# Turned features stored feature by feature, and tile 2's products placed among tile 1's layers

## What was changed

`turned` becomes [128, 32 features, 512 samples] in place of [128, 512 samples, 32 features]. All copies into it then write consecutive elements, where they wrote one element every 128 bytes. The products read a sample's columns one every 2,048 bytes, as weights and as the moving operand, where they read consecutive ones. In TensorE's program, tile 1's last three turns stand ahead of tile 0's products, tile 2's turns stand around tile 1's `turn_pairs`, and tile 2's four parts of products stand between tile 1's first-layer steps; VectorE and ScalarE follow that order with their copies. There are 16 warm-up matmuls at the start in place of 12, and in the tail two ahead of `turn_pairs(3)` in place of three, and none behind it in place of one.

```diff
@@ -57,9 +57,8 @@
 TRG = 4
 GROUPS = [[range(0, 4), range(4, 8), range(8, 12), range(12, COLD - 2), range(COLD - 2, COLD)]] * NTILES
 TRS = max(map(len, GROUPS))
-WARM_UP = 12
-KEEP_WARM = (0, 0, 0)
-KEEP_WARM_TAIL = (3, 1)
+WARM_UP = 16
+KEEP_WARM_TAIL = (2, 0)
 PARTS = 4
 
 
@@ -86,7 +85,7 @@
 
 TURN_ORDER = [("rows", 0, 0), ("bottom",), ("rows", 0, 1), ("rows", 0, 2), ("rows", 0, 3), ("rows", 0, 4),
               ("rows", 1, 0), ("rows", 1, 1), ("rows", 1, 2), ("rows", 1, 3), ("rows", 1, 4), ("rows", 2, 0),
-              ("pairs", 0), ("rows", 2, 1), ("pairs", 1), ("rows", 2, 2), ("rows", 2, 3), ("rows", 2, 4),
+              ("pairs", 0), ("rows", 2, 1), ("rows", 2, 2), ("rows", 2, 3), ("rows", 2, 4), ("pairs", 1),
               ("rows", 3, 0), ("pairs", 2), ("rows", 3, 1), ("rows", 3, 2), ("rows", 3, 3), ("rows", 3, 4), ("pairs", 3)]
 FILL = {what: u for u, what in enumerate(TURN_ORDER)}
 assert len(FILL) == sum(map(len, GROUPS)) + NTILES + 1
@@ -123,7 +122,7 @@
         lower = sb("lower", [128, 2, MOST, D], fp32r)
         onehot = sb("onehot", [128, SLOTS, 2, B], fp32r)
         gathered_sb = sb("gathered_sb", [128, 2, COLD, D])
-        turned = sb("turned", [D, B, FP])
+        turned = sb("turned", [D, FP, B])
         bottom_sb = sb("bottom_sb", [128, NTILES, D])
         bottom_t = sb("bottom_t", [D, B])
         ident = sb("ident", [128, 128])
@@ -262,7 +261,7 @@
         def copy_rows(eng, copy, t, j):
             u, fs = FILL["rows", t, j], GROUPS[t][j]
             eng.wait_ge(turn_ready, u + 1)
-            copy(turned[:, samples(t), fs[0]:fs[-1] + 1].rearrange("p b f -> p f b"),
+            copy(turned[:, fs[0]:fs[-1] + 1, samples(t)],
                  turn_ps[:, u % 2, 0:len(fs), :]).then_inc(turn_copied[u % 2], 1)
 
         def copy_pairs(eng, copy, t):
@@ -334,7 +333,7 @@
                 nc.vector.tensor_copy(y_sb[0:1, samples(t)], h2_ps[0:1, 256:256 + TILE]).then_inc(y_ready, 1)
 
             nc.vector.memset(warm_sb[:, :], 0.0).then_inc(pads_set, 1)
-            nc.vector.memset(turned[:, :, F:FP], 0.0).then_inc(pads_set, 1)
+            nc.vector.memset(turned[:, F:FP, :], 0.0).then_inc(pads_set, 1)
             nc.vector.memset(packed[:, :, ONES_COLUMN], 1.0).then_inc(pads_set, 1)
 
             dve.wait_ge(hot_offsets_loaded, 16)
@@ -353,17 +352,18 @@
             nc.vector.tensor_tensor(w1s[:, :], w1b_sb[:, 0, :], w1b_sb[:, 1, :], ALU.add).then_inc(w1s_made, 1)
 
             copy_rows(dve, nc.vector.tensor_copy, 1, 2)
+            copy_rows(dve, nc.vector.tensor_copy, 1, 4)
             make_z(0)
             pack_dve(0)
             copy_rows(dve, nc.vector.tensor_copy, 2, 0)
             make_z(1)
             pack_dve(1)
             relu_1(0)
-            copy_y(0)
-            relu_1(1)
             copy_rows(dve, nc.vector.tensor_copy, 2, 2)
             copy_rows(dve, nc.vector.tensor_copy, 2, 4)
+            copy_y(0)
             make_z(2)
+            relu_1(1)
             pack_dve(2)
             copy_rows(dve, nc.vector.tensor_copy, 3, 0)
             copy_y(1)
@@ -402,7 +402,7 @@
 
             def copy_pick(i):
                 act.wait_ge(pick_ready, i + 1)
-                copy(turned[:, :, COLD + i], pick_ps[:, i % 2, :]).then_inc(pick_copied[i % 2], 1)
+                copy(turned[:, COLD + i, :], pick_ps[:, i % 2, :]).then_inc(pick_copied[i % 2], 1)
 
             def copy_bottom():
                 u = FILL["bottom",]
@@ -445,14 +445,13 @@
 
             act.wait_ge(small_loaded, 32)
             copy_rows(act, copy, 1, 3)
-            copy_rows(act, copy, 1, 4)
             pack_act(0)
             copy_pairs(act, copy, 0)
             pack_act(1)
             copy_rows(act, copy, 2, 1)
             relu_2(0)
+            copy_rows(act, copy, 2, 3)
             copy_pairs(act, copy, 1)
-            copy_rows(act, copy, 2, 3)
             pack_act(2)
             relu_2(1)
             copy_pairs(act, copy, 2)
@@ -534,7 +533,7 @@
                 for j in range(FP // PARTS * part, FP // PARTS * (part + 1)):
                     for q in range(STRIPS):
                         b = TILE * t + FP * q + j
-                        last = nc.tensor.matmul(acc[FP * q:FP * (q + 1), j, 0:G], turned[:, b, :], turned[:, b, 0:G],
+                        last = nc.tensor.matmul(acc[FP * q:FP * (q + 1), j, 0:G], turned[:, :, b], turned[:, 0:G, b],
                                                 start=True, stop=True)
                 if part == PARTS - 1:
                     last.then_inc(prod_ready, 1)
@@ -580,12 +579,6 @@
                 pe.wait_ge(y_ready, LAST)
                 for _ in range(n):
                     nc.tensor.matmul(h2_ps[:, 0:384], ident[:, :], bottom_t[:, 0:384], start=True, stop=True)
-
-            def keep_warm(n):
-
-                pe.wait_ge(z_made, 4)
-                for _ in range(n):
-                    nc.tensor.matmul(pick_ps[:, 0, :], ident[:, :], bottom_t[:, :], start=True, stop=True)
 
             def layer_2(t):
                 if t >= 1:
@@ -618,16 +611,16 @@
                     turn_rows(t, j)
                 if i == 3:
                     turn_bottom()
+            turn_rows(1, 2)
+            turn_rows(1, 3)
+            turn_rows(1, 4)
             products(0, 0)
-            turn_rows(1, 2)
             products(0, 1)
-            turn_rows(1, 3)
+            layer_1_bottom(0)
             products(0, 2)
-            layer_1_bottom(0)
             products(0, 3)
-            turn_rows(1, 4)
+            turn_rows(2, 0)
             products(1, 0)
-            turn_rows(2, 0)
             products(1, 1)
             turn_pairs(0)
             products(1, 2)
@@ -636,23 +629,24 @@
             layer_1(0, 1)
             layer_1(0, 2)
             turn_rows(2, 1)
+            turn_rows(2, 2)
             layer_2(0)
-            turn_pairs(1)
-            layer_1_bottom(1)
-            layer_3(0)
-            for c in range(KC):
-                layer_1(1, c)
-            turn_rows(2, 2)
             turn_rows(2, 3)
             turn_rows(2, 4)
+            turn_pairs(1)
             products(2, 0)
+            layer_1_bottom(1)
             products(2, 1)
+            layer_3(0)
+            layer_1(1, 0)
+            products(2, 2)
+            layer_1(1, 1)
+            products(2, 3)
+            layer_1(1, 2)
+            turn_rows(3, 0)
+            layer_2(1)
+            turn_pairs(2)
             layer_1_bottom(2)
-            products(2, 2)
-            products(2, 3)
-            layer_2(1)
-            turn_rows(3, 0)
-            turn_pairs(2)
             layer_3(1)
             for c in range(KC):
                 layer_1(2, c)
@@ -660,11 +654,8 @@
             layer_2(2)
             layer_1_bottom(3)
             layer_3(2)
-            keep_warm(KEEP_WARM[0])
             turn_rows(3, 2)
-            keep_warm(KEEP_WARM[1])
             turn_rows(3, 3)
-            keep_warm(KEEP_WARM[2])
             turn_rows(3, 4)
             for part in range(PARTS):
                 products(3, part)
```

## The computation

```python
e = jnp.stack([tbl_0[ids[:, 0]], ..., tbl_26[ids[:, 26]]], axis=1)        # 512 x 27 x 128
interactions = jnp.einsum('bfd,bgd->bfg', e, e).reshape(B, F * F)
x = interactions[:, TRIL_IDX]                                             # 351 pairs
z = jnp.concatenate([r_bottom_mlp_out, x], axis=1)
h = jnp.concatenate([z, r_bottom_mlp_out], axis=1)                        # 512 x 607
h = jnp.maximum(h @ W_top1 + b_top1, 0.0)                                 # 512 x 512
h = jnp.maximum(h @ W_top2 + b_top2, 0.0)                                 # 512 x 256
y = h @ W_top3                                                            # 512 x 1
```

## Where the time went without the edit

| what | value |
|---|---|
| runs | 123.05, 124.12, 124.28 us; median 124.12 us |
| profiled execution | 123.8 us; its span in the trace 122.0 us |
| busy: TensorE matmul / its weight load | 103.8 us (85%) / 86.8 us (71%) |
| busy: VectorE / ScalarE / GpSimd | 63.3 us / 54.7 us / 70.1 us |
| mean granted clock of TensorE | 0.944 of full |
| chain that ended last | TensorE 80%, issue 6%, DMA 4%, VectorE 4%, ScalarE 3% |

### Profiler output for the unedited kernel

The page is one execution under the profiler, slowest core; times in us unless marked ns, Lnnn a source line. Parts: engine busy times, 40 slices in busy tenths (PEclk is TensorE's granted clock), DMA queues, the critical chain, the costliest instruction groups (busy, mean ns, idle before and its releaser), DMA issues.

```text
span 122.0 us, 3496 instructions
## 1 busy us (share of the span) xinstructions
PE 103.8 (85%) x1532; PEld 86.8 (71%) x1532; DVE 63.3 (52%) x98; ACT 54.7 (45%) x82; POOL 70.1 (57%) x70
## 2 busy tenths in 40 slices
PE   5939999999999999995959889949999875319993
PEld 5927888888888888883848779928898754315790
DVE  5397999998998999940334060070062221040020
ACT  4078588899999979443221044010041340020102
POOL 2778878878887787877787877778680000000000
PEclk9985999999999999999999999996799999955899
DMA  2899999999798311112121212212120000000000
GB/s 47 257 347 392 358 384 388 386 386 335 194 335 270 135 46 43 48 44 63 48 69 50 63 50 55 58 43 69 44 70 22 0 0 5 5 0 5 0 0 1
DMA packets 8049, 15.60 MB, mean 128 GB/s; under 512 B 2657, under 2 KB 3681, under 8 KB 8034
## 3 DMA queue, kind: packets, MB, share of 16 engines
q1 hardware_dynamic: 5842, 11.18, 27.0%
q0 software_dynamic: 2048, 4.20, 11.8%
q10 hardware_dynamic: 144, 0.00, 0.1%
HBM read 15.37 MB, written 0.00 MB: 126 GB/s over the span
## 4 chain that ended last, share of the span: by engine, by line
PE 80%; issue 6%; DMA 4%; DVE 4%; ACT 3%; SPq 1%; ACTq 0%
PE pick_ps L513 37%; PE h_ps L562 7%; PE h_ps L600 6%; PE prod_ps L537 6%; PE turn_ps L480 5%; PE pick_ps L537 5%; DMA raw<-hot_dram 4%; PE h_ps L582 4%; PE h_ps L552 4%; ACT turned L384 2%; DVE turned L265 2%; DVE h L329 2%; PE h_ps L608 2%; PE turn_ps L497 1%; PE h_ps L573 1%
## 5 line engine op out<-in xcount | busy, mean ns | idle before, releaser
L257 POOL DMA_INDIRECT gathered_sb<-tbl_dram,ids_sb x64 | 69.4, 1084 | 20.8 <-issue 18.6
L513 PE MATMUL pick_ps<-onehot,upper 128*128 128x512 f32 x94 | 37.9, 418 | 2.0 <-ACT upper L384 2.0
L513 PE MATMUL pick_ps<-onehot,lower 128*128 128x512 f32 x94 | 35.7, 391 | 0.0
L303 DVE TENSOR_SCALAR onehot<-shifted 128x1024 fp32r<-128x1024 f32 x43 | 28.8, 730 | 0.0
L513 PEld LDWEIGHTS pick_ps<-onehot,upper 128*128 128x128 f32 x94 | 18.5, 198 | 6.1 <-ACT upper L384 2.2
L513 PEld LDWEIGHTS pick_ps<-onehot,lower 128*128 128x128 f32 x94 | 17.9, 190 | 3.6
L384 ACT ACTIVATE turned<-turn_ps 128x512 f32<-128x512 f32 (+1 forms) x13 | 12.6, 969 | 15.3 <-PE turn_ps L480 15.3
L384 ACT ACTIVATE upper<-raw 128x1024 fp32r<-128x1024 f32 (+1 forms) x11 | 12.4, 1127 | 8.6 <-DMA raw<-hot_dram 4.6
L290 DVE TENSOR_TENSOR lower<-raw,upper 128x1024 fp32r<-128x1024 f32 (+1 forms) x11 | 14.2, 1289 | 2.0 <-ACT upper L384 2.0
L384 ACT ACTIVATE turned<-pick_ps 128x512 f32<-128x512 f32 x11 | 12.5, 1132 | 4.5 <-PE pick_ps L513 4.5
L399 ACT ACTIVATE shifted<-hot_ids_sb,hot_offsets_sb 128x512 f32<-128x512 int32 x20 | 13.3, 724 | 0.0
(11 more groups left out here) (45 smaller groups left out, 78.8 us busy)
## 6 DMA issues: line engine op xcount, KB each, us to landing
raw<-hot_dram SPq DMA_DIRECT2D x8, 512.0 KB, 8.1
hot_ids_sb<-hot_ids_dram SPq DMA_DIRECT2D x11, 256.0 KB, 7.3
raw<-hot_dram SPq DMA_DIRECT2D x3, 640.0 KB, 4.9
gathered_sb<-tbl_dram,ids_sb POOLq DMA_INDIRECT x64, 2.9
w1p_sb<-w1p_dram SPq DMA_DIRECT2D x1, 768.0 KB, 7.3
w1b_sb<-w1b_dram SPq DMA_DIRECT2D x1, 512.0 KB, 10.6
w_sb<-w_dram SPq DMA_DIRECT2D x1, 512.0 KB, 7.3
bottom_sb<-bottom_dram SPq DMA_DIRECT2D x1, 256.0 KB, 9.6
```

The source lines that it names most:

```text
L257: nc.gpsimd.indirect_dma_start(out=gathered_sb[:, t % 2, f, :], out_offset=None, in_=cold_tables[f], in_offset=bass.IndirectOffsetOnAxis(a ...
L303: nc.vector.tensor_scalar(onehot[:, p % SLOTS, :, :], shifted[:, i % 2, :, :], float(2 * k), None, ALU.is_equal).then_inc(onehot_made, 1)
L513: last = nc.tensor.matmul(pick_ps[:, i % 2, :], half[:, i % 2, c, :], onehot[:, p % SLOTS, c % 2, :], start=(s == 0), stop=(s == len(steps ...
```

## Timing with the edit

Run time went up by 3.5%.

The changed kernel took 127.92 us (median of three, 127.72 to 128.69) against 124.12 us: 1.035 of the time before, interval 1.024 to 1.046. The profiled execution took 127.92 us with a span of 126.1 us, 4.1 us more than before.

What follows compares the result with a forecast made beforehand. From 60 us on TensorE's own order was taken to bound the kernel, its holes being waits for copies and a few pauses. Gains of 2.0 + 1.1 + 0.6 + 0.5 + 1.6 = 5.8 us gave 118.3 us, range 115.5 to 123.5.

Steps and rivals of the forecast that it cites:

- the sum: From 60 us on: 2.0 + 1.1 + 0.6 + 0.5 + 1.6 = 5.8 us gained, with no term for dearer product reads.
- a rival with a chance of 0.2: Products of tiles 0 to 2: TensorE pays about twofold for reading scattered columns, time about 130 us; chance 0.2.
- The rival's price: A product's 16 ns (1.28 us for 80) become 32, costing 12.3 us over 768 recorded matmuls of tiles 0 to 2.
- the hole and its low clock: The 5 us from 80 on: 2.0 us of TensorE's idle time back, 1.1 us from the first layer's bottom part.
- The copies: Last tile's 512-column copy from 1.03 to about 0.6 us, its successor by 0.2: 0.6 us; copies at 62 to 64 us, 0.5.
- the copies of the picks: Before 60 us: the picks keep TensorE busy, so little gain was expected there.
- The tail's own change: Tail: one fewer of three idle matmuls (4.00 us) gives 1.3 us, dropping the one behind `turn_pairs` 0.3; 1.6 in the sum.

## Afterwards

### Why the prediction was wrong

The forecast was faster, 118.3 us; the kernel became slower, 127.92 us. **The main cause is the scattered read of the products' operands:** a recorded product matmul takes 28 ns (256 in 7.18 us) in place of 10 ns (128 in 1.28 us), and the products fill 29.9 us of TensorE in place of 13.2. With the new layout alone, in the old order, the kernel took 130.51 us, 1.065 of before; with the new order alone, a quarter of a tile's products took 0.68 us again in place of 1.90; and with both operands read from consecutive elements (the wrong ones, so that the products are other numbers) and all else of the change kept, the kernel took 116.82 to 122.57 us.

- **The step that failed** is the sum itself: it left the products at their old cost, a term of nothing where 16.7 us were measured, and kept dearer reads as a rival with a chance of 0.2. The rows gave no price for a scattered read by TensorE, but they gave one for the copies' scattered writes, and the change moved the scatter from the copies, few and mostly off the critical path, to 512 small matmuls that lie on it. That deserved the likeliest case.
- **The rival's price** was about right by two errors that offset each other, which is luck. It took 16 ns a matmul from a row of the chain that counted 80, where the trace has 128 in that time, so 10 ns; and it took a factor of two, where 2.8 was measured. So 16 ns more were forecast and 18 measured. Its 12.3 us for tiles 0 to 2 compare with about 12 measured there; the rest of the 16.7 us falls in the last tile, where it filled pauses. Its time counted the gains of the sum too (124.1 + 12.3 - 5.8 is 130.6, "about 130"); 127.92 was measured.
- **The gains of the sum (5.8 us)** came only in part. With scattered reads in both, the new order took 51.1 us from the first product to the last tile's products and the old order 54.3: 3.2 us less, where the hole and its low clock were forecast to give 3.1, though the clock was full in both. With the old layout, the new order took 44.5 us there against 44.8 before, in the executions that were profiled. The waits for copies were gone, but pauses of 0.6 to 1.6 us, 4.7 us together, which the profile puts down to nothing but issue, had come in their place, and the sum hadn't counted them. The whole times say the same: with the reads made cheap and all else of the change kept, one of four executions took 116.82 us at full clock, 5.5 less than the fastest of before (122.32), and the others 121.1 to 122.6 us at an average clock of 0.957 to 0.972; with the order alone, ten executions took 118.0 to 125.5 us. What decides between them isn't shown, since the fastest were not profiled.
- **The hole at 80 us and its low clock** went as forecast: the first layer's part of the bottom output for tile 2, 2.01 us at half clock before, took 0.89. TensorE was busy for 4.45 us of the five in place of 2.98, at a clock of 1.00 in place of 0.83. The slow products are not the reason: with the new order and the old layout it was 4.41 us, also at 1.00.
- **The copies** became cheaper as forecast: the last tile's 512-column copy fell from 1.03 to 0.60 us, the 256-column one behind it from 0.60 to 0.43. In the first 57 us the copies of the picks fell from 1,132 to 581 ns and nothing moved (the first product at 57.4 and 57.5 us), as forecast.
- **The tail's own change** gave less than the 1.6 us forecast. From the last product to the turn of the packed pairs it took 6.5 us before, 2.1 with the new layout alone, where all three idle matmuls still stood but ran at full clock (2.13 us in place of 4.00), and 1.7 after the whole change. So 4.3 of the 4.8 us came with the slow products, behind which there was neither a pause nor a low clock, and 0.4 with one idle matmul fewer; the forecast had priced it at half clock. From the turn to the end the three kernels took 8.7, 8.4 and 8.6 us.

Slow products thus hid much of their own cost. TensorE had 12.8 us more of work, and the span grew by 4.1 us, because 8.7 us of idle time went: 3.8 us from the first product to the last tile's, of which 2.1 were gone with the new layout alone, and 4.3 from there to the turn of the packed pairs.

The Trainium skill, page "SBUF — State Buffer" (section "Door 1: The DMA port swizzle"), states that accesses which each cross to another 16-byte line pay. The runs agree that a step of 16 bytes costs (0.43 us on 0.70 for 64 recorded matmuls), but not that the line is all: with a step of 2,048 bytes each element lies in another line as well, and it costs 1.20 us.

What stays open: what makes the pauses. Two packets on the instruction queue fall into the eight microseconds around the last tile's products before, but no run took them away, and the changed kernel has two there as well, without a pause.

### What to carry to other kernels

A layout has a writer and a reader: count the elements that each moves on the critical path, and put the scatter on the side that is idle or has few instructions. Price a scattered operand by a run of one small matmul phase before trusting a sum that leaves its cost unchanged; where no row prices it, the nearest row (here a scattered copy) is the likelier guess than none. When a phase becomes slower and the kernel loses less than that, look at which pauses and which low clock it hid, since making the phase fast again brings them back.

### What was not expected of the hardware

**Both reads add.** For a part of 64 recorded matmuls: 0.70 us with both operands consecutive, 1.09 with the moving operand scattered, 1.34 with the weights scattered, 1.90 with both. The Trainium skill, page "TensorE: Matmul & The Clock Gate" (section "Step-by-step: what each phase is for"), says that moving operand and weight load have independent read ports, so that a load takes no bandwidth from a running matmul. If that were all, the slower read could hide the other and both would take 1.34 us.

**Scattered products slow other engines.** The tile's transposes into `z` and the copy of the packed pairs (durations min, median, max in ns) in the changed kernel, and that copy with the weights alone made consecutive:

```profile
L312 DVE STREAM_TRANSPOSE z<-prod_ps x4: 541/932/2490, 65.9 to 93.8; 128x448 f32<-128x448 f32 x2, 128x384 f32<-128x384 f32 x2
...
L312 DVE STREAM_TRANSPOSE z<-pick_ps x4: 540/595/650, 75.7 to 116.4; 128x448 f32<-128x448 f32 x2, 128x384 f32<-128x384 f32 x2
```

```profile
L384 ACT ACTIVATE packed_t<-turn_ps x4: 490/1106/1776, 70.8 to 118.0; 128x384 f32<-128x384 f32 x4
```

```profile
L384 ACT ACTIVATE packed_t<-turn_ps x4: 491/506/540, 68.0 to 111.5; 128x384 f32<-128x384 f32 x4
```

VectorE's transpose took up to 2.49 us in place of 0.54 and ScalarE's copy up to 1.78 in place of 0.49, where products with both operands scattered ran beside them; with one operand scattered, or both 16 bytes apart, they kept their times (at most 0.65 and 0.54 us). The section "Who interferes with whom" of the Trainium skill's page "SBUF — State Buffer" says that TensorE and ScalarE never wait on anyone; the 1.78 us differ from that, and so does a ScalarE copy from SBUF to SBUF that took up to 1.00 us in place of 0.36. What the engines share there isn't shown.

**A clock that doesn't matter.** With both operands scattered, the last tile's products took 7.14 us with the clock near its lower level (0.53 over 3.6 of them) and 7.18 us at 2.4 GHz. Consecutive products do follow it: in the kernel before, a quarter of tile 2's products took 0.78 us at a granted clock of 0.99 and the next 1.25 us at 0.50.
